# Two of the eight expert passes moved from the last turn of a head pipeline to its first, with expert weights in SBUF tensors of their own

## The edit

The expert of a group of 4 units is now given by a table: the first half's four experts, then the second half's experts 2, 3, 0 and 1. Units 16 to 23 (experts 2 and 3 of the second half) and the second half's four logits are done in the first turn, which gets a list of its own. The choice of the second half is split: comparisons and the choice between experts 2 and 3 in the first turn, the rest in the last. The weights stay in SBUF tensors of their own, so that the five late transfers go. The lists of the fill, of the middle turns and of the last turn are all reordered.

```diff
+ORDER = tuple((0, n) for n in range(E1)) + ((1, 2), (1, 3), (1, 0), (1, 1))
+FILL_UNITS, FIRST_UNITS = E1 * F1, (E1 + 2) * F1
+NARROW_UNITS = FIRST_UNITS + F1
...
+FIRST = {
+    "pe": """Va l4 +Pa L1a Vb l5 H0b L1b +Pk l6 l7 X1 L2a L2b u16 H1c G1 X2 L3a u17 d16 L3b u18 +Pq u19 d17 G2 X3 L4a
+        L4b d18 u20 L5a d19 u21 +Pv u22 L5b G3 X4 L6a u23 d20 d21 d22 G4 d23 L6b X5 +L0a +L0b +M0 +M2 G5 X6 Pg
+        +M4 G6 Ka Kb""".split(),
+    "act": """Sv H Va m4 e3 +Ba +Ue m5 +Ul m6 L1 Vb m7 +Pk X1 L2 +F v16 v17 v18 h6 +Pq X2 L3 +Sk v19 v20 X3 w4 +Z v21
+        +Pv L4 v22 L5 +Sq v23 X4 L6a w5 +Q L6b X5 X6 Pg G6 h4 x1 Ka Kb""".split(),
...
 LAST = {
-    "pe": """-C0d H0a -C0s -C1r L1a L1b -C1d -C1s H0b -C2r -C2d X1 H1a -C2s L2a -C3r H1b -C3d H1c -C3s L2b L3a
-        -C4r G1 -C4d Va L3b -C4s X2 -C5r L4a -C5d G2 -C5s L4b -C6r Vb -C6d X3 -C6s L5a z0 L5b -C7r G3 -C7d u16
-        Pg -Oa X4 -Ob G4 -Na u17 d16 -Nb u18 X5 L6a L6b u19 d17 G5 -Wa d18 u20 X6 -Wb Ka u21 Kb d19 u22 G6 d20
-        C0d d21 C0s z1 u23 C1r u24 C1d l4 C1s u25 C2r d22 C2d d23 C2s u26 C3r d24 C3d l5 C3s u27 l6 C4r u28 C4d
-        d25 C4s u29 C5r u30 Oa C5d d26 C5s d27 C6r d28 C6d u31 l7 C6s d29 Sa C7r Na d30 C7d d31 Sb Ob Ia Nb Wa
-        Ib Wb""".split(),
+    "pe": """-C0d H0a -C0s H0b -C1r L1a -C1d L1b -C1s -C2r X1 -C2d L2a -C2s H1a H1b -C3r L2b z0 -C3d H1c -C3s G1 -C4r
+        L3a -C4d -C4s X2 -C5r L3b -C5d L4a -C5s u24 -C6r Va -C6d L4b -C6s G2 -C7r X3 -C7d L5a L5b Vb Pg -Oa -Ob
+        G3 X4 -Na L6a L6b G4 X5 -Nb u25 G5 X6 -Wa Ka -Wb Kb G6 u26 C0d d24 C0s u27 C1r d25 C1d u28 C1s d26 C2r
+        d27 C2d C2s d28 C3r u29 C3d u30 C3s Oa C4r u31 C4d C4s Sa C5r Na C5d C5s d29 C6r z1 d30 C6d C6s d31 C7r
+        C7d Ob Sb Nb Ia Wa Ib Wb""".split(),
...
-        q2, kst, vs = e["q2"], e["kst"], e["vs"]
+        q2, kst, vs = (sb(n, [2, T]) for n in ("q2", "kst", "vs"))
...
+        mid_hid = [half_of(x[:, 1, :], n) for x in (kst, vs) for n in range(2)]
...
-            steps(0, 0, before=False)
+            for s in FIRST[engine]:
+                if s[0] == "+":
+                    step(s[1:], 1, 1)
+                else:
+                    step(s, 0, 0)
...
-                sp.wait_ge(dcopy, upto(dcopy, ITEMS - 2, 3 * n + 1))
-                sp.dma_start(w1_late[n].rearrange("p (e k) -> p e k", k=F1 * P),
-                             e["w1_in"][:, 2 * n:2 * n + 2]).then_inc(late_in, 16)
...
                 if s == "u":
-                    narrow = EARLY_UNITS <= n < NARROW_UNITS
-                    after(pe, e_gelu, n if narrow else n - 2)
-                    w = unit_late(w1_late, n) if late(n) else chunk(e_w1[:, e], f)
-                    mm(b_x[0][:] if narrow else b_up[n % 3][:], w, xn[:, cols(g)]).then_inc(e_up, 1)
+                    (g, e), f = ORDER[n // F1], n % F1
+                    if n == FILL_UNITS:
+                        pe.wait_ge(e_log, 2 * E1)
+                    after(pe, e_gelu, n if FILL_UNITS <= n < NARROW_UNITS else n - 2)
+                    mm(up_bank(n)[:], chunk(e_w1[:, e], f), xn[:, cols(g)]).then_inc(e_up, 1)
...
-        e = dict(q2=q2, kst=kst, vs=vs, w1=kst[:].rearrange("p two (a f) -> p (two a) f", f=F1 * P),
-                 w2=vs[:].rearrange("p two (a f k) -> p (two a) f k", f=F1, k=P),
-                 wg=q2[:, 1, 0:E1 * P].rearrange("p (e k) -> p e k", k=P), vec=sb("e_vec", [P, E1 * F1 + 2 * E1 + H1])[:])
+        e = dict(w1=sb("e_w1", [P, E1, F1 * P])[:], w2=sb("e_w2", [P, E1, F1, P])[:], wg=sb("e_wg", [P, E1, P])[:],
+                 vec=sb("e_vec", [P, E1 * F1 + 2 * E1 + H1])[:])
```

More of the change, by code:

```diff
@@ L73 @@
 GROUPS = T // HALF
[L74 to L77 removed]
+UNITS = GROUPS * E1 * F1
+ORDER = tuple((0, n) for n in range(E1)) + ((1, 2), (1, 3), (1, 0), (1, 1))
+FILL_UNITS, FIRST_UNITS = E1 * F1, (E1 + 2) * F1
+NARROW_UNITS = FIRST_UNITS + F1
 def after(eng, sem, count):
@@ L137 @@
[L137 to L140, removed]
+    "pe": """-C0d L1a -C0s +Pa -C1r L1b -C1d H0b -C1s -C2r L2a Va -C2d X1 -C2s -C3r -C3d +Pk G1 -C3s L2b -C4r H1c
+        -C4d L3a -C4s X2 -C5r L3b Vb -C5d L4a -C5s +Pq -C6r L4b -C6d G2 -C6s L5a -C7r X3 -C7d Pg -Oa -Ob +Pv L5b
+        L6a G3 X4 L6b G4 -Na H4a -Nb X5 +M0 G5 +L0a +M2 +L0b X6 -Wa -Wb G6 Ka Kb +M4""".split(),
@@ new lines @@
+    "act": """-C0d Sv e3 L1 -C1d +Ba +Ue -C2d +Ul H Va -C3d X1 +Pk L2 -C4d X2 L3 -C5d +F Vb +Pq -C6d -C7d +Sk Pg L4 h4
+        -Oa +Z X3 +Sq +Pv -Ob L5 h6 L6a X4 e5 -Na L6b X5 -Nb X6 +Q G6 Ka Kb""".split(),
+    "dve": """-C0s G0 -C1r -C1s L0 -C2r Y0 L1 -C2s -C3r +E -C3s G1 -C4r L2 +T01 -C4s +T02 -C5r +T03 -C5s -C6r L3 Y1
+        -C6s G2 -C7r +T11 Y2 +T12 +T13 +D +Sq L4 +T21 G3 L5 Y3 L6a +T22 G4 +Dq Y4 +T23 -Ra -Rb G5 L6b Y5 +M3 -Wa
+        Eg -Wb +M4 Eq""".split(),
+    "pool": """L1a L1b L2a L2b L3a L3b L4a L4b L5a -Oa L5b L6a -Ob L6b +L0a +L0b +J""".split(),
+}
@@ new lines @@
+FILL = {
+    "pe": """u0 Pa b u1 Pk u2 u3 l0 u4 d0 d1 d2 u5 Pq d3 d4 u6 l1 u7 j5c d5 u8 u9 d6 u10 d7 u11 l2 Pv d8 u12 u13 u14
+        d9 d10 l3 d11 d12 u15 d13 d14 d15 M0 L0a x L0b j14c M2 M4 H0u""".split(),
+    "act": """h1 e0 Ba Ue b v0 Pk v1 v2 m0 Ul v3 v4 Pq v5 F v6 m1 v7 v8 v9 Sk w0 h2 Sq v10 v11 Z v12 Pv m2 v13 w1 m3
+        v14 v15 Q w2 w3 x""".split(),
+    "dve": """T01 T02 b T03 E T11 T12 T13 Sq D T21 T22 T23 s0 s1 Dq M3 x M4""".split(),
+    "pool": """L0a L0b J""".split(),
+}
+FIRST = {
[4 more added lines that the diff above has]
+        +Pv L4 v22 L5 +Sq v23 X4 L6a w5 +Q L6b X5 X6 Pg G6 h4 x1 Ka Kb""".split(),
+    "dve": """G0 L0 Y0 +E +T01 L1 G1 Y1 L2 +T02 +T03 s2 L3 G2 +T11 Y2 +T12 +T13 +D G3 Y3 +T21 L4 +Sq +T22 +Dq G4 L5 Y4
+        +T23 L6a L6b Eq s3 G5 Y5 +M3 +M4 Eg""".split(),
+    "pool": """L1a L1b L2a L2b L3a L3b L4a L4b L5a L5b L6a L6b +L0a +L0b +J x""".split(),
+}
@@ new lines @@
+LAST = {
+    "pe": """-C0d H0a -C0s H0b -C1r L1a -C1d L1b -C1s -C2r X1 -C2d L2a -C2s H1a H1b -C3r L2b z0 -C3d H1c -C3s G1 -C4r
[3 more added lines that the diff above has]
+        C7d Ob Sb Nb Ia Wa Ib Wb""".split(),
+    "act": """-C0d -C1d H L1 X1 -C2d Sv L2 -C3d y0 -C4d X2 -C5d L3 -C6d Va v24 L4 -C7d Vb Pg X3 h7 -Oa e10 L5 X4 -Ob
+        L6a X5 -Na L6b -Nb v25 X6 Ka Kb G6 z0 C0d v26 v27 C1d v28 C2d C3d v29 Oa C4d v30 C5d v31 C6d e8 Na C7d
+        w6 w7 Ob Nb y1 h11""".split(),
+    "dve": """-C0s -C1r G0 -C1s Y0 -C2r L0 -C2s -C3r -C3s -C4r G1 L1 -C4s -C5r L2 -C5s -C6r -C6s Y1 -C7r G2 L3 L4 Y2
+        G3 Y3 L5 G4 Y4 -Ra G5 Y5 -Rb -Wa L6a Eg -Wb C0s L6b Eq C1r C1s C2r C2s C3r C3s C4r C4s C5r ra C5s C6r
+        C6s C7r s4 Ra rb Rb Wa Wb""".split(),
+    "pool": """L1a L1b L2a L2b L3a L3b L4a L4b L5a L5b -Oa -Ob L6a L6b""".split(),
@@ L214, in l1_attention @@
         sumt = sb("sumt", [HALF])
+        keep = sb("keep", [T])
         wide = ctx.enter_context(nc.psum_tensor("wide", [P, T], F32))
@@ new lines, in l1_attention @@
+        hid_late = [half_of(x[:], n) for x in (cv, al) for n in range(2)]
+        late_y = [half_of(ks[:, 0, :], n) for n in range(2)]
+        e_y = [y_out[:, 0:HALF], half_of(st[:].rearrange("p c v -> p (c v)"), 0),
+               half_of(st[:].rearrange("p c v -> p (c v)"), 1), half_of(dl[:].rearrange("p c v -> p (c v)"), 0),
+               y_out[:, HALF:T], half_of(dl[:].rearrange("p c v -> p (c v)"), 1), late_y[0], late_y[1]]
+        e_logit = [half_of(x[:], n) for x in (osb, o2) for n in range(2)]
@@ L244, in l1_attention @@
+        e_above = [x.bitcast(U32) for x in (half_of(gmt[:, 1, :], 0), half_of(gmt[:, 1, :], 1), half_of(aqk[:, 1, :], 0))]
+        kept = [half_of(keep[:], n).bitcast(U32) for n in range(2)]
+        hidden = lambda n: (e_hid if n < FILL_UNITS else mid_hid if n < FIRST_UNITS else hid_late)[n % 4]
         e_b1, e_b2, e_bg = e_vec[:, 0:E1 * F1], e_vec[:, E1 * F1:E1 * (F1 + 1)], e_vec[:, E1 * (F1 + 1):E1 * (F1 + 2)]
-        b_up, b_down, b_logit = (b_l[0], b_l[1], b_g[0]), (b_g[1], b_o[0]), b_o[1]
+        b_ups = (b_l[0], b_l[1], b_g[0])
@@ L246, in l1_attention @@
+        up_bank = lambda n: (b_ups[n % 3] if n < FILL_UNITS or n >= NARROW_UNITS else b_o[0] if n < FIRST_UNITS else b_x[0])
+        b_down = (b_g[1], b_o[0], b_g[1], b_o[0], b_o[1], b_o[1], b_x[1], b_g[1])
+        b_logit = (b_o[1], b_o[0])
         o_last, norm_last = b_o[::-1], (b_g[0], b_l[0])
-        down_late, l_late = (b_x[1], b_x[1], b_g[1], b_x[1]), b_x[0]
         counters = Counters(nc, ctx)
@@ L324, in l1_attention, with steps @@
         out_sent = sem("out_sent", 0)
-        late = lambda n: n >= EARLY_UNITS
         def turns(engine, step):
-            def steps(i, p, before=True, behind=True):
+            def steps(i, p):
                 for s in TURN[engine]:
                     if s[0] == "-":
-                        if before:
-                            step(s[1:], i - 1, 1 - p)
+                        step(s[1:], i - 1, 1 - p)
                     elif s[0] == "+":
-                        if behind:
-                            step(s[1:], i + 1, 1 - p)
+                        step(s[1:], i + 1, 1 - p)
                     else:
```

(120 more changed lines are left out.)

37 lines of the change are left out of this document (2 added, 35 removed).

## What the kernel has to compute

```python
def _L1_attn_ref(x, Wq, Wk, Wv, ...):          # 8 heads of 128
    def step(S, inputs):
        q_t, k_t, v_t, g_t, b_t = inputs
        S = S * jnp.exp(g_t)[..., None]
        delta = b_t[..., None] * (v_t - jnp.einsum('bhd,bhdv->bhv', k_t, S))
        S = S + k_t[..., None] * delta[:, :, None, :]
        return (S, jnp.einsum('bhd,bhdv->bhv', q_t, S))
    ...
def _L1_ffn_ref(x, W1, b1, W2, b2, Wg, bg):    # 4 experts, 128 -> 512 -> 128
    gate_logits = jnp.einsum('bld,de->ble', x, Wg) + bg
    idx = jnp.argmax(jax.nn.softmax(gate_logits, axis=-1), axis=-1)
    h = jax.nn.gelu(jnp.einsum('bld,edf->belf', x, W1) + b1[None, :, None, :], approximate=False)
    y = jnp.einsum('belf,efd->beld', h, W2) + b2[None, :, None, :]
    out = jnp.einsum('beld,ble->bld', y, jax.nn.one_hot(idx, N_EXPERTS, dtype=x.dtype))
    return out
...
s = _L1_attn_ref(xn, ...)
g = _silu(_L1_ffn_ref(xn, ...))
x = x + s * g
```

## Where the time went without the edit

| what | value |
|---|---|
| time, 3 runs | 594.13, 595.62, 610.26 us; median 595.62 us |
| the profiled execution | 591.86 us; span 590.1 us on its slowest core |
| spans of the 8 cores | 585.4 to 590.1 us |
| busy share of the span | PE 88%, DVE 69%, ACT 63%, POOL 50% |
| chain that ended last | PE 58%, DVE 13%, ACT 7%, issue 7% |
| PE clock over 40 slices | 0.9 in nearly all, 0.8 and 0.6 early in layer 1, 0.6 in one slice near the end |

### One profiled run, no edit

How to read it: one execution, slowest core, us unless ns; L and a number is a source line. 1 busy time by engine, 2 the same in 40 slices (tenths; PEclk the granted TensorE clock), 3 DMA queues, 4 the chain that set the end, 5 groups by cost and what they waited for, 6 DMA issues and landing times.

```text
span 590.1 us, 21911 instructions; the slowest of 8 cores (585.4 to 590.1 us)
## 1 busy us (share of the span) xinstructions
PE 518.0 (88%) x9535; PEld 336.6 (57%) x9535; DVE 404.7 (69%) x676; ACT 373.2 (63%) x637; POOL 296.6 (50%) x331
## 2 busy tenths in 40 slices
PE   0787869967799899899989989998998998899996
PEld 0353334434466576567657756765765766776553
DVE  6989815585786779778777877877797686324116
ACT  3237868865555775767677476767757674467554
POOL 0000020049649567766866786686678578642000
PEclk9999979998688999999999999999999999699999
DMA  7900000000000000000000000000000002300000
GB/s 225 304 14 2 0 1 1 0 2 3 3 3 2 3 4 2 3 2 4 4 3 3 3 3 4 3 2 3 5 3 2 4 3 64 102 3 1 2 0 37
DMA packets 5376, 12.30 MB, mean 21 GB/s; under 512 B 480, under 2 KB 2592, under 8 KB 4896
## 3 DMA queue, kind: packets, MB, share of 16 engines
q1 hardware_dynamic: 5280, 10.89, 6.1%
HBM read 10.37 MB, written 0.52 MB: 18 GB/s over the span
## 4 chain that ended last, share of the span: by engine, by line
PE 58%; DVE 13%; ACT 7%; issue 7%; POOL 0%; DVEq 0%; SPq 0%; ACTq 0%; POOLq 0%
PE bank L398 43%; PE wide L398 14%; DVE ks L951 2%; DVE aw L934 2%; DVE al L937 2%; ACT at L740 1%; ACT at L808 1%; ACT aw L816 1%; DVE st L1061 1%; PE bank L403 1%; DVE sumt L973 1%; DVE gm L1021 1%; DVE small L976 1%; DVE gam L985 1%; DVE rt L1054 0%
## 5 line engine op out<-in xcount | busy, mean ns | idle before, releaser
L1144 POOL TENSOR_TENSOR kq<-kq,dec 128x512 f32<-128x512 f32 x96 | 114.9, 1197 | 59.7 <-PE bank L398 57.5
L398 PE MATMUL wide<-xn,packs 128*128 128x512 f32 x128 | 68.4, 661 | 4.0 <-SPq L109 2.9
L398 PE MATMUL bank<-kq,ks 128*32 128x32 f32 (+2 forms) x2944 | 65.6, 208 | 5.8 <-POOL ks L1147 5.4
L398 PEld LDWEIGHTS bank<-kq,ks 128*32 128x32 f32 (+1 forms) x2944 | 53.8, 118 | 23.4 <-issue 8.5
L1147 POOL TENSOR_TENSOR ks<-ks,dec 128x256 f32<-128x256 f32 x96 | 64.8, 675 | 0.0
L846 ACT ACTIVATE dl<-bank 128x128 f32<-128x128 f32 x64 | 17.8, 278 | 62.3 <-PE bank L398 62.1
L1144 POOL TENSOR_TENSOR kq<-kq,al 128x512 f32<-128x512 f32 x16 | 24.6, 1536 | 58.9 <-PE bank L398 58.9
L1061 DVE SCALAR_TENSOR_TENSOR st<-st,etot,bank 128x128 f32<-128x128 f32 x48 | 16.4, 342 | 44.3 <-PE bank L398 44.3
L398 PEld LDWEIGHTS bank<-gm,akk 32*32 32x32 f32 (+1 forms) x2432 | 37.3, 112 | 15.4 <-issue 7.6
L398 PE MATMUL bank<-gm,akk 32*32 32x16 f32 (+2 forms) x2432 | 42.7, 188 | 0.4 <-issue 0.2
L398 PEld LDWEIGHTS bank<-xb,gmc 32*32 32x32 f32 (+1 forms) x2304 | 28.8, 110 | 19.0 <-issue 10.2
(11 more groups left out here) (275 smaller groups left out, 1297.9 us busy)
## 6 DMA issues: line engine op xcount, KB each, us to landing
packs<-in_packs SPq DMA_DIRECT2D x1, 2104.0 KB, 18.6
z_wab<-in_wab SPq DMA_DIRECT2D x1, 1152.0 KB, 13.5
kst<-in_w SPq DMA_DIRECT2D x1, 1024.0 KB, 13.7
vs<-in_w SPq DMA_DIRECT2D x1, 1024.0 KB, 14.7
z_x_tok<-in_x SPq DMA_DIRECT2D x2, 256.0 KB, 6.4
z_x_chan<-in_x_t SPq DMA_DIRECT2D x1, 512.0 KB, 10.8
at<-in_w SPq DMA_DIRECT2D x1, 512.0 KB, 4.6
cq<-in_w SPq DMA_DIRECT2D x1, 512.0 KB, 4.2
```

Source lines behind the costliest of these rows:

```text
L398: return nc.tensor.matmul(out, lhsT, rhs, start=start, stop=stop, **tile)
L1144: G.tensor_tensor(x, x, ahead[:, part].unsqueeze(1).unsqueeze(3).to_broadcast([P, 2, n // 2, h]), ALU.mult).then_inc(lup, 1)
```

## A guess before measuring

The prediction took TensorE to bound the last turn. From 595.6 us it took 12 us for the last turn, added 3 us for the first and zero for the middle turns: 586.6 us, likeliest 586, range 576 to 597 us.

## Measured

Slower: a run takes 10.7% more time than it did.

| kernel | runs | median us | lowest and highest us |
|---|---|---|---|
| before | 10 | 596.34 | 594.13 and 610.26 |
| changed | 9 | 671.03 | 655.31 and 674.0 |

The change makes the kernel slower by about 11%: the ratio of undisturbed runs is 1.107, 95% interval 1.099 to 1.115. In some runs the cores of one die show a lower clock and take up to some 20 us more (in single runs of the kernel before even 50); runs and cores without this are called undisturbed here. Two of the nine runs of the changed kernel were, with 655.31 and 663.78 us.

A forecast was written before the change was run, and what follows sets the result against it.

The forecast's parts named there:

- the new order of the middle turns: Six middle turns: TensorE busy 56.7 of 60 us at full clock, so a few microseconds either way; counted as zero.
- The first turn: Takes in the 17.2 us of products; fillers keep TensorE busier and bring back part of the clock; delays charged 3 us.
- The last turn: TensorE-bound last turn: 20 products, 17.2 us, leave it; not all is gained, it gives 12 us.
- its first stretch: Last turn, levels ahead of item 7's own chunks: about 9 products leave, half of their 7.7 us counted as gain.
- The chain: Last turn, between item 7's chunks: about 11 products leave; at 2.6 us a chunk, 8 of 9.5 us comes.
- The duration of one product: TensorE: one product of 512 columns is 0.86 us of the chain of waits.
- The rival: Middle turns each wait 1.5 us more, last turn gives only 5 us at low clock: 602.6 us; no separate chance given.

## Looking back

### Why the prediction was wrong

**The main cause of the loss is the new order of the middle turns, which the prediction counted as zero.** It reasoned that TensorE is busy for 56.7 of 60 us there, so that a new order can move six turns "by a few microseconds either way". That is a bound on the gain only. With the old lists of the middle turns put back into the changed kernel the undisturbed runs took 610.3 and 614.9 us, where the changed kernel's took 655.3 and 663.8 us; with the new middle lists alone, and no expert moved, the kernel took 645.5 us instead of 596. A middle turn at full clock went from 51.5 to 57.9 us with the same 48.1 us of TensorE work: the difference is waiting. All six together went from 309.4 to 360.0 us. Six times 6.4 us are 38.4 of these 50.6 us; most of the rest stands in the turn right behind the first, which took 67.9 us at a granted clock of 0.87 (50.9 us at 1.00 before).

**How the order costs it.** TensorE stopped in each turn for results that ScalarE and VectorE had behind other work in their own lists. In the turn at full clock it waited 1.29 us for VectorE's eviction of the last level, which stands behind the gates of the finished head; 1.02 us for its eviction of level 4, behind two element-wise steps of which the first had itself stood 3.40 us for TensorE's output products; 0.96 us for ScalarE's output gate, behind a table load and a Silu; and 0.56 and 0.74 us at two other places. Moving those evictions and the steps before them forward on ScalarE and VectorE, and loading no table twice, cut the six middle turns from 360.0 to 335.1 us, about half of the loss. Where the other half lies stays open. The Trainium skill, "PSUM — Partial Sum Buffer", section "Engine vs sequencer instructions", says that the queues of ScalarE, VectorE and GpSimd are strict FIFO and that matmuls keep program order. The runs here agree: when three TensorE steps were moved forward instead, TensorE stood 2.35 us at one of them while work behind it was held, and the kernel took 698.6 us.

**No single list is at fault.** Putting back ScalarE's middle list alone gave 681 us, TensorE's and ScalarE's 736 us, ScalarE's and VectorE's 668 us, while all four gave 610 and 615 us. The lists of a turn are one schedule.

**The first turn was charged too little.** The prediction charged 3 us for the 17.2 us of products that it takes in, as idle time and a recovering clock would pay for most of them. It cost 10.4 us (50.5 to 60.9). The clock did recover, from 0.72 to 0.92 of full, and so TensorE's busy time grew by only 8.5 us (44.1 to 52.6). But the idle time did not fill: it went from 6.5 to 8.3 us. That products in an ordered list push the steps behind them back, and the waits with them, is the likely reading; no run isolates it.

**The last turn gave too little, and the step that failed is its first stretch.** The prediction said 12 us: 4 us from the stretch ahead of item 7's own chunk chain (half of the 7.7 us of nine products) and 8 us from the chain. The chain and what follows it gave 6.3 us (27.9 to 22.5 and 12.5 to 11.6 us), near what was said, though a chunk took 3.2 us (22.5 us over seven) and not the estimated 2.6 us. The stretch ahead did not get shorter but 2.6 us longer (57.2 to 59.8 us): TensorE's idle time there rose from 3.2 to 10.4 us and its clock was 0.86 instead of 0.91. So the turn gave 3.8 us (97.6 to 93.8) on this core; over the eight cores it took 95.3 to 101.8 us before (median 97.3) and 92.4 to 98.4 us (median 95.9) with the new last list behind the old middle lists, so the gain is within the spread. Whether it was the missing products or the new order of that stretch that brought out the waits is not isolated.

**The duration of one product was right** (0.86 us before and after), and so were the 17.2 us of work moved. Without the new middle order the change is a loss all the same, of some 15 us: a longer first turn, a turn behind it of 55 to 58 us instead of 51 to 52, and hardly a gain in the last one.

**The rival had the mechanism and not the size.** The prediction's way to the other side named 1.5 us more waiting in each middle turn and a last turn that gives only 5 us, as its levels stay at a low clock. Both came: 6.4 us a turn at full clock, and 3.8 us from a last turn with the lower clock in its levels. Its sum was 602.6 us, and it charged 3 us for the first turn too.

The extra table loads, the first suspect in the trace (6 instead of 4 a turn, 1.28 us each), were not the main cause: without them the kernel took 657.3 us.

### What to carry to other kernels

TensorE's busy share of 95% says that a new order can gain at most about 5% by removing waits; it says nothing on what it can lose. When a diff rewrites the ordered lists of all engines, follow for each step of the bounding engine where the eviction that it waits for now stands in the other engine's list, and price what stands ahead of it. Work between the steps of a dependency chain can be worth much less where it is taken out than it costs where it is put: 17.2 us of it gave 3.8 us here and cost 10.4 us.

### What the runs showed of the hardware

The granted clock of TensorE differed with the order: over the six middle turns it was 0.99 of 2.4 GHz in the old order (TensorE busy for 289.1 of 309.3 us) and 0.95 in the new one (304.4 of 360.0 us), on core 7 of each. The lower clock is not what makes the turns long: at a clock of 1.00 a turn of the changed kernel already takes 57.9 us instead of 51.5, and its turns at 0.94 and 0.97 took 58.0 to 59.7 us. In the slowest order tried (736 us, with TensorE's and ScalarE's old middle lists) the mean clock of the cores was 0.83 to 0.87.
